# The shared tile of the next group done ahead of the second dense stage, and the routing weights spread through DRAM

**Profiler page.** How to read it: one execution, slowest core, us unless ns; L and a number is a source line. 1 busy time by engine, 2 the same in 40 slices (tenths; PEclk the granted TensorE clock), 3 DMA queues, 4 the chain that set the end, 5 groups by cost and what they waited for, 6 DMA issues and landing times.

```text
span 942.5 us, 12343 instructions
## 1 busy us (share of the span) xinstructions
PE 868.8 (92%) x3936; PEld 706.6 (75%) x3936; DVE 763.0 (81%) x1695; ACT 419.4 (45%) x716; POOL 382.2 (41%) x665
## 2 busy tenths in 40 slices
PE   5366469989999999999999999999999999999998
PEld 4256357867888888888888888888788888888776
DVE  6767978769788897988979889798897988877663
ACT  3273334544445444454444544445444454443431
POOL 8889686354342343423334244242442424110000
PEclk9587869999999999999999999999999999999999
DMA  6865432127344353443525435254362533321302
GB/s 164 177 155 138 142 81 49 44 68 164 93 113 130 73 150 83 122 121 80 150 66 143 121 74 155 59 150 112 80 154 66 147 97 93 104 64 53 89 13 75
DMA packets 74904, 99.22 MB, mean 105 GB/s; under 512 B 44083, under 2 KB 44083, under 8 KB 69840
## 3 DMA queue, kind: packets, MB, share of 16 engines
q1 hardware_dynamic: 49080, 89.01, 37.0%
q0 software_dynamic: 25760, 9.42, 5.0%
HBM read 55.06 MB, written 25.60 MB: 86 GB/s over the span
## 4 chain that ended last, share of the span: by engine, by line
PE 81%; DVE 7%; POOL 5%; issue 4%; DMA 1%; SPq 1%; ACT 0%; POOLq 0%; DVEq 0%
PE ps L1512 27%; PE ps L1550 22%; PE ps L1474 22%; PE ps L1543 4%; POOL x_tile L449 2%; PE ps L1569 2%; PE ps L1402 1%; SPq L345 1%; PE ps L1480 1%; PE ps L1558 1%; DVE z_tile L1058 1%; DVE blocks L1070 1%; PE ps L1448 1%; DVE same L880 1%; DVE st L1049 1%
## 5 line engine op out<-in xcount | busy, mean ns | idle before, releaser
L510 POOL TENSOR_TENSOR sc<-st 125x4 f32<-125x4 f32 x40 | 8.4, 211 | 343.4 <-DVE st L1049 188.4
L1550 PE MATMUL ps<-w_lo,h_hi 128*125 128x512 f32 x320 | 126.3, 395 | 0.0
L1550 PE MATMUL ps<-w_hi,h_hi 128*125 128x512 f32 x320 | 126.0, 394 | 0.0
L1550 PE MATMUL ps<-w_hi,h_lo 128*125 128x512 f32 x320 | 126.0, 394 | 0.0
L1512 PE MATMUL ps<-xT_hi,w_hi 128*128 128x500 f32 x380 | 108.2, 398 | 4.9 <-issue 3.1
L1117 DVE TENSOR_TENSOR x_tile<-ps,x_tile 125x512 f32<-125x512 f32 x80 | 54.3, 682 | 70.9 <-PE ps L1550 69.1
L536 POOL DMA_INDIRECT u_tile<-edge_sums,table_row x76 | 98.9, 1302 | 29.7 <-issue 21.2
L680 ACT ACTIVATE xn_tile<-x_tile,sc 125x512 f32<-125x512 f32 x80 | 58.7, 806 | 107.3 <-POOL sc L563 95.8
L1512 PE MATMUL ps<-xT_hi,w_lo 128*128 128x500 f32 x380 | 102.9, 393 | 0.0
L717 ACT ACTIVATE h_hi<-hid 128x500 fp32r<-128x500 f32 x80 | 48.5, 626 | 121.9 <-DVE hid L1122 121.9
L1512 PE MATMUL ps<-xT_lo,w_hi 128*128 128x500 f32 x380 | 101.3, 388 | 0.0
(11 more groups left out here) (215 smaller groups left out, 1779.1 us busy)
## 6 DMA issues: line engine op xcount, KB each, us to landing
xn_tile<-blocks SPq DMA_DIRECT2D x304, 64.0 KB, 2.0
x_tile<-in_x SPq DMA_DIRECT2D x20, 896.0 KB
z_tile<-blocks SPq DMA_DIRECT2D x272, 64.0 KB
out<-x_tile SPq DMA_DIRECT2D x19, 896.0 KB
edge_sums<-sums SPq DMA_DIRECT2D x4, 672.0 KB
x_tile<-in_x SPq DMA_DIRECT2D x20, 104.0 KB
out<-x_tile SPq DMA_DIRECT2D x19, 104.0 KB
edge_sums<-sums SPq DMA_DIRECT2D x4, 448.0 KB
```

The lines of the kernel that those rows point to most:

```text
L1550: op = t.matmul(ps[0:P, ffn2_bank(g, j), :], lhs[:, m, j * P:(j + 1) * P], rhs[:, m, :], start=False, stop=m == MC - 1 and n == 2)
```

**Timings so far.**

| what | value |
|---|---|
| median of 3 runs | 943.82 us (943.24 to 944.71) |
| the profiled execution | 944.22 us, span 942.5 us |
| TensorE matmul (PE) busy | 868.8 us, 92% |
| weight loads (PEld) busy | 706.6 us, 75% |
| VectorE (DVE) busy | 763.0 us, 81% |
| ScalarE (ACT) busy | 419.4 us, 45% |
| GpSimd (POOL) busy | 382.2 us, 41% |
| chain that ended last | PE 81%, DVE 7%, POOL 5%, issue 4%, DMA 1% |
| granted TensorE clock, mean | 0.96 of full speed |
| moves `xn_tile<-blocks` | 304 DMAs of 64 KB, 2.0 us from issue to landing |

**Computes.**

```
x = x + relu(segment_sum(norm * (layernorm(x) @ W.T + b)[row], col))   # edges and self loops
n = layernorm(x)
gate_probs = softmax(n @ gate_w.T)
top_v, top_i = top_k(gate_probs, 4); top_v = softmax(top_v)
combine = einsum('tk,tke->te', top_v, one_hot(top_i, 16))
routed = sum over e of combine[:, e:e+1] * (gelu(n @ re_w1[e] + re_b1[e]) @ re_w2[e] + re_b2[e])
shared = mean over j of (gelu(n @ se_w1[j] + se_b1[j]) @ se_w2[j] + se_b2[j])
out = x + routed + shared
```

**Patch.** The tile of logits and shared experts of group g+1 is computed between the graph product of group g+2 and the second dense stage of group g, and the gate of group g+1 is worked out during that second stage. The four spreading matmuls and their constant matrix are gone: ScalarE copies the turned weights to `logits_f`, a DMA writes them to a tensor in DRAM, and four DMAs read them back, each row to 32 partitions, into `u_tile`, the buffer that the edge rows of a later group are fetched into afterwards. PSUM banks, and the order of work on every engine and on the DMA queue, are arranged anew. Cut to its core:

```diff
+    weights = nc.dram_tensor("routing_weights", [G * E, GN], F32, kind="Internal").ap()
...
+        def gnn_bank(g, j):
+            return j if g < 2 else [4, 5, 6, 0][j]
...
         def ffn1_bank(g, m):
-            return [1, 0, 2, 3, 0][m] if g == G - 1 else (m + 1) % (MC + 1)
...
+            return [0, 1, 2, 3, 4 if g == 0 else 1][m]
...
+        FFN2_BANK = [2, 3, 4, 5]
+        TR = [5, 6]
...
+            def write_weights(g):
+                sp.wait_ge(comb_copied, g + 1)
+                sp.dma_start(weights[g * E:(g + 1) * E, :], logits_f[0:E, :]).then_inc(weights_out, 16)
+            def spread_weights(g):
+                sp.wait_ge(weights_out, 16 * (g + 1))
+                sp.wait_ge(z_ready, J * min(max(g + 3, 4), G))
+                a = 128 // F
+                for m in range(MC):
+                    rows = weights[g * E + m * a:g * E + (m + 1) * a, :]
+                    sp.dma_start(u_tile[:, m, 0:GN], rows.unsqueeze(1).to_broadcast((a, F, GN))).then_inc(weights_in[m], 16)
...
             def body(g):
-                if g == 0:
-                    move_x(1)
-                if 1 <= g and g + XS - 1 < G:
+                ahead = 6 if g < G - 2 else 16
+                if g + 1 < G:
+                    move_x(g + 1, 0, ahead)
+                write_weights(g)
+                if g < G - 2:
+                    move_x(g + 1, 6, 11)
+                spread_weights(g)
+                if g < G - 2:
+                    move_x(g + 1, 11, 16)
+                if g >= 1:
+                    store(g - 1)
+                if g >= 1 and g + XS - 1 < G:
                     load(g + XS - 1)
                 if g + 3 < G:
                     move_z(g + 3)
-                if g + 2 < G:
-                    move_x(g + 2)
-                if g < G - 1:
-                    store(g)
             first()
...
             def body(g):
                 if g + 3 < G:
                     ln1(g + 3)
-                if g == 0:
-                    ln2(2)
-                if g + 4 < G:
-                    fetch(g + 4)
-                if 0 < g < G - 2:
+                if g >= 1 and g + 3 < G:
+                    pool.wait_ge(weighed, J * (g + 1))
+                    fetch(g + 3)
+                if g + 2 < G:
                     ln2(g + 2)
...
                 after(act, lg_turned, g)
+                after(act, weights_out, 16 * g)
                 sc.activation(logits_f[:, :], ps[:, ffn1_bank(g, MC), 0:GN], ACT.Copy).then_inc(act_done, 1)
...
             def copy_shared(g):
                 act.wait_ge(act_done, 6 * g + 2)
-                if g == G - 1:
-                    act.wait_ge(ffn2_done, J * g)
+                after(act, ffn2_done, J * g)
                 sc.activation(h_lo[SH0:128, MC, :], hid[SH0:128, MC, :], ACT.Copy)
                 sc.activation(h_hi[SH0:128, MC, :], hid[SH0:128, MC, :], ACT.Copy).then_inc(h_hi_ok, 1)
+            def comb_copy(g):
+                act.wait_ge(comb_turned, g + 1)
+                sc.activation(logits_f[0:E, :], ps[0:E, SMALL, 0:GN], ACT.Copy).then_inc(comb_copied, 1)
             def comb_high(g):
-                act.wait_ge(comb_turned, g + 1)
...
             def body(g):
-                logits(g)
-                gelu_shared(g)
+                comb_copy(g)
                 copy_shared(g)
+                comb_high(g)
+                if g == G - 2:
+                    x_high(g + 1)
                 gelu(g, 0)
-                if g == 0:
-                    z_hi(2, 0)
-                    z_hi(2, 1)
-                tanh(g, 0)
                 gelu(g, 1)
-                if g == 0:
-                    z_hi(2, 2)
-                    z_hi(2, 3)
-                tanh(g, 1)
-                if g == 0:
-                    scale2(1)
-                elif g + 3 < G:
+                if g + 3 < G:
                     scale1(g + 3)
                 gelu(g, 2)
-                gelu(g, 3)
-                comb_high(g)
                 h_high(g, 0)
                 h_high(g, 1)
+                gelu(g, 3)
+                if g < G - 2:
+                    x_high(g + 1)
                 h_high(g, 2)
                 h_high(g, 3)
-                if g == 0:
-                    scale1(3)
                 if g + 1 < G:
-                    x_high(g + 1)
+                    logits(g + 1)
+                    gelu_shared(g + 1)
+                    tanh(g + 1, 0)
                 if g + 2 < G:
                     scale2(g + 2)
+                if g + 1 < G:
+                    tanh(g + 1, 1)
                 if g + 3 < G:
                     z_high(g + 3)
...
             def weigh(g, m):
                 dve.wait_ge(act_done, 6 * g + 3 + m)
-                dve.wait_ge(spread, J * g + m + 1)
-                v.tensor_tensor(hid[:, m, :], ps[:, SPREAD[m % 2], 0:GN], hid[:, m, :], ALU.mult).then_inc(weighed, 1)
+                dve.wait_ge(weights_in[m], 16 * (g + 1))
+                v.tensor_tensor(hid[:, m, :], u_tile[:, m, 0:GN], hid[:, m, :], ALU.mult).then_inc(weighed, 1)
...
             def body(g):
+                shared_low(g)
+                comb_low(g)
+                if g == G - 2:
+                    x_rest(g + 1)
+                if g + 2 < G:
+                    z_rest(g + 2)
                 if g + 3 < G:
                     stats1(g + 3)
-                gate_probs(g)
-                if g == 0:
-                    z_low(2, 0)
-                    z_low(2, 1)
-                shared_low(g)
-                if g == 0:
-                    z_low(2, 2)
-                    z_low(2, 3)
-                gate_combine(g)
-                if g == 0:
-                    x_turn(1)
-                elif g + 3 < G:
-                    add_edges(g + 3)
-                    z_turn(g + 3)
-                comb_low(g)
-                if g + 2 < G:
-                    residual1(g + 2, 0)
-                weigh(g, 0)
-                weigh(g, 1)
-                h_low(g, 0)
-                h_low(g, 1)
-                if g + 2 < G:
-                    residual1(g + 2, 1)
-                weigh(g, 2)
-                weigh(g, 3)
-                if g + 2 < G:
-                    residual1(g + 2, 2)
-                h_low(g, 2)
-                h_low(g, 3)
-                if g + 2 < G:
-                    residual1(g + 2, 3)
-                if g == 0:
-                    add_edges(3)
-                    z_turn(3)
-                residual2(g, 0)
-                if g + 1 < G:
-                    x_rest(g + 1)
-                residual2(g, 1)
-                if 0 < g < G - 2:
-                    x_turn(g + 2)
-                residual2(g, 2)
-                residual2(g, 3)
-                if g == 0:
-                    x_turn(2)
-                if g + 3 < G:
-                    z_rest(g + 3)
                 weigh(g, 0)
                 weigh(g, 1)
                 h_low(g, 0)
                 h_low(g, 1)
                 weigh(g, 2)
+                if g + 2 < G:
+                    residual1(g + 2, 0)
                 weigh(g, 3)
                 h_low(g, 2)
+                if g < G - 2:
+                    x_rest(g + 1)
                 h_low(g, 3)
+                if g + 2 < G:
+                    for j in range(1, J):
+                        residual1(g + 2, j)
+                if g + 1 < G:
+                    gate_probs(g + 1)
+                if g + 3 < G:
+                    add_edges(g + 3)
                 residual2(g, 0)
+                if g + 3 < G:
+                    z_turn(g + 3)
+                if g + 1 < G:
+                    gate_combine(g + 1)
+                if g == G - 3:
+                    x_turn(g + 2)
                 residual2(g, 1)
                 residual2(g, 2)
                 residual2(g, 3)
+                if g < G - 3:
+                    x_turn(g + 2)
             first()
+            start()
+            for g in range(1, G):
                 body(g)
         @block.tensor
...
             def ffn1_wait(g, m):
-                pos = (m + 1) % (MC + 1)
-                if pos == 0:
+                if m == MC:
                     pe.wait_ge(xT_lo_ok, xT_parts(g))
+                    after(pe, act_done, 6 * (g - 1) + 4)
+                elif g == 0:
+                    pe.wait_ge(x1_done, J + m + 1)
+                elif m == 0 and g + 1 < G:
+                    pe.wait_ge(x1_done, J * (g + 2))
+                elif m == 0:
+                    pe.wait_ge(act_done, 6 * (g - 1) + 3)
+                elif m == 1:
+                    pe.wait_ge(act_done, 6 * g + 2)
+                else:
+                    pe.wait_ge(out_ready, J * (g - 1) + m - 1)
...
+            def ffn2_start(g, j):
+                if j < 2:
+                    pe.wait_ge(act_done, 6 * g + 5 + j)
+                elif g + 2 < G:
+                    pe.wait_ge(x1_done, J * (g + 2) + j - 1)
...
-            def spread_comb(g, m):
-                if m == 0:
-                    pe.wait_ge(h_lo_ok, 6 * g + 2)
```

(254 more changed lines are left out.)

144 lines of the change are left out of this document (12 added, 132 removed).

**After the run.** The kernel now needs 35.5% more time.

The changed kernel took 1278.85 us (median of 4 runs, 1277.71 to 1279.93) beside 943.68 us: ratio 1.3549, 95% interval 1.3526 to 1.3573. The profiled execution took 1279.93 us, its span was 1278.1 us. The forecast was slower, 1070 us with a range of 990 to 1115; the time lies far above it.

A forecast was written before the change was run, and what follows sets the result against it. TensorE was taken to bound the kernel before, at 39.5 us a group; afterwards a loop of about 45 us plus 2 to 3. About 16 groups times 8 us is 128, less a few for matmuls: 1070 us, range 990 to 1115.

The forecast's parts named there:

- Step 1: TensorE, kernel before: it bounds each 39.5 us group; removing four spreading matmuls saves 0.9 us a group, 18 over twenty.
- Step 2: Shared buffer of turned blocks: the early shared tile needs its input some 16 us earlier, closing a loop of 47 to 48 us.
- Step 3: DMA queue: sixteen moves, 10.0 us, plus 2.5 for the weights' write and four spreads, and 2 us of landing.
- Step 4: After the moves land: high part copied 2.2 us, last low part 0.6, then the shared tile's twelve matmuls 2.8.
- the allowance: 2 to 3 us a group added because weighing, the fetch of edge rows and VectorE's low part come late.
- The first part: From the shared tile's end through gate, edge rows, z turned and moved, to normalised rows turned on VectorE: 24.5 us.
- the parts: High part copied in 2.2 us and last low part in 0.6, between the moves' landing and the shared tile.
- the two moves in a row: Moving z, 10.0 us and 2 of landing, then the sixteen moves of normalised rows, 10.0 us, through one buffer.

**Why the direction was right and the size wrong.**

**Main cause.** The larger part of the 335 us is the routing weights' way through DRAM, which the prediction had priced as a detail. Put alone into the untouched old order, with a buffer of its own, it took the kernel from 944.9 to 1182.7 us, 238 of the 335. About half of that is the shape of the four DMAs that spread the weights: each reads 4 rows of 2 KB and repeats them over 32 partitions. With the same bytes read from 16 rows (each row written four times) the time fell from 1182.7 to 1071.7 us in the old order (111 us), from 1278.9 to 1149.4 in the changed one (129 us), and from 1320.6 to 1232.2 (88 us) in a third, in which the shared tile stood behind the second dense stage. (1149.4, 1320.6 and the 1152.1 below are single runs, the others medians of four.)

The runs can be set in one row from the kernel before to the changed one: weights through DRAM from 16 rows, own buffer, old order, 127 us more (1071.7); the new order of all engines, 64 more (1135.7); one buffer shared with the edge rows, 14 more (1149.4); 4 rows, not 16, 129 more (1278.9). The shares depend on the order of the steps. In the new order, reading nothing back at all gave 1152.1 us, no less than reading from 16 rows; the 208 us above the kernel before that remain there belong to the new order, the write and the waits on the shared buffer together.

**Step 1, TensorE bounds the kernel before, and four matmuls a group are worth 0.9 us: the bound was right, and the gain could not show.** In the kernel before, one group looked like this (busy time of PE, PEld, DVE, ACT and POOL, then granted clock, DMA share and GB/s):

```profile
400.00:439.50 39.50, 39.50 (x177) 32.09 (x176) 34.07 (x77) 18.50 (x32) 14.53 (x30) 1.00 0.44 112
```

After, TensorE is busy 74% of the span, and in the nine experiments 74% to 85%, so what four matmuls are worth was never measured.

**Step 2, the early shared tile closes a loop through the one buffer of turned blocks: right for the changed kernel, its length too short.** The chain after reads as forecast: edge rows added, z turned, z moved, normalised rows turned and moved, high and low parts, shared tile. From the end of a shared tile (551.6 us, the start of the z moves less the 9.1 us measured in the next group) the rows were turned after 23.3 us; forecast was 24.5. The loop took 57.6 us in the trace (between two of ScalarE's copies of the logits, one a group), not 47 to 48. It was not the only loop: with the spreads left out, a group still took 52.7 us on average, on a chain through the weighing and the fetch of edge rows into the shared buffer, for which the prediction had added 2 to 3 us. So with the spreads at no cost the time, 1152.1 us, would still lie above the range.

**Step 3, "the weights' write and four spreads among them, an estimated 2.5 us more, and 2 us of landing": this step failed.** Sixteen moves with the spreads among them were priced at 14.5 us from first issue to last landing. They took 23.7 (574.93 to 598.58): the queue stood 2.6 us longer at the first move behind the spreads, and the last move landed after 8.5 us, not 2. The spreads were priced by their issue alone, with nothing for their bytes. In flight they left the 16 DMA engines busy for 0.33 of the time (93 GB/s); from 16 rows it was 0.92 (232 GB/s). The Trainium skill, "DMA: Bandwidth & Descriptors", section "Why a DMA increments its semaphore by 16 and not by 1", states that a DMA uses the largest number of engines up to 16 that divides the outermost dimension of both its sides. By that rule 4 rows against 128 partitions make an estimated 4 engines, and 16 rows 16. The traces agree: most slices below stand at 0.1 to 0.2 in the changed kernel (4 of 16 is 0.25) and at 0.9 with 16 rows. The packet records show it too. The four reads are 512 packets of 2000 bytes; in the changed kernel four of them are under way at once for most of the time, and they took 12.9 us (583.8 to 596.7); with 16 rows it is mostly 14 to 17 at once, and they took 4.4 us (587.1 to 591.5). A single packet was no slower from 4 rows (0.09 us on average, with 16 rows 0.12), so it is the number of packets at once that differs, and not the reading of the same rows again. Why the queue stands at the first move behind the spreads is not shown. The DMA view of the two kernels while the spreads fly, 40 slices, busy tenths of the 16 engines, first after the change, then with 16 rows:

```profile
DMA  7058002112223012222012112222222692594494
```

```profile
DMA  9302771006979899989999898999999999999999
```

**Step 4, 2.8 us from the moves' landing to the shared tile and 2.8 us for it: both too small.** They took 6.0 and 5.2 us. The low part stands in VectorE's order behind the late weighing; the 2 to 3 us that the forecast added for lateness cover most of that. The tile's matmuls run at half clock. The stretches of the changed kernel before the tile, during it and after it, in the same columns:

```profile
598.50:604.50 6.00, 0.00 (x0) 0.00 (x0) 3.11 (x7) 3.26 (x7) 5.08 (x4) 0.56 0.50 142
604.60:609.80 5.20, 5.20 (x13) 4.21 (x14) 4.35 (x7) 0.00 (x0) 2.29 (x6) 0.53 0.62 94
610.30:622.00 11.70, 11.70 (x54) 9.45 (x53) 9.52 (x34) 4.12 (x8) 2.04 (x6) 1.00 0.08 18
```

TensorE had idled for 10.4 us; twelve matmuls then took 5.2 us at a clock of 0.53, about the lower level of 1.2 GHz, and the stretch after them was at 1.00. The Trainium skill, "TensorE: Matmul & The Clock Gate", section "What's actually happening", says that the throttled state is the default and that activity releases it; these rows agree.

**The sum of the misses.** 44.6 us were counted for the loop, before the allowance. The first part came out 1.2 us shorter, moves and spreads 9.2 longer, the parts 3.2 longer, the tile 2.4 longer: 58.2 us, and the copies of the logits at the two ends of this group stand 58.3 apart (551.54 to 609.82), those of the next 57.6. From the first of the twenty copies to the last it is 736.0 us before and 1066.7 after: 331 of the 335 us.

**What the experiments corrected.** After the result I first held the order alone for the cause. That fell: with the old order kept, weights through DRAM even from 16 rows cost 127 us. Weighing then began 8.3 us after the turned weights were copied and not 3.7, as these rows show, first of the kernel before and then of that run:

```profile
422.55 0.58 ACT L760 ACTIVATE h_hi<-ps 48x500 fp32r<-48x500 f32 x1 [1.15 <-PE ps L1558]
426.29 1.25 DVE L1122 TENSOR_TENSOR hid<-ps,hid 128x500 f32<-128x500 f32 x2
```

```profile
558.33 0.56 ACT L781 ACTIVATE h_hi<-ps 48x500 fp32r<-48x500 f32 x1
566.60 0.68 DVE L1143 TENSOR_TENSOR hid<-w_tile,hid 128x500 f32<-128x500 f32 x1 [4.92 <-DMA w_tile<-routing_weights]
```

The second dense stage waited for it and restarted at half rate (six matmuls in 2.92 us, later twelve in 2.83): 45.6 us a group on average (410.0 to 865.8). I next held the shared buffer for the second cause; a buffer of its own gave back only some 14 us (1149.4 to 1135.7, the first a single run). Taking the first norm's statistics ahead of the wait for the z moves gave 18 more (1117.3), and the two moves in a row are what then bounds a group. Two attempts to put the shared tile back behind the second dense stage ended at 1232.2 us, and with an own buffer at 1161.8, on chains of their own, so they do not show what the place of the tile is worth. Not tried is the new order with the spreads done by matmuls, so the price of the order with nothing else changed stays open.

**What to carry to other kernels.**

Price a DMA by when its last byte lands and by how many of the 16 engines its outermost dimension lets it use, not by its issue: here 4 rows against 16 were worth 88 to 129 us. What follows in the same queue can wait behind it, as the last move did for 8.5 us. Before four cheap matmuls are traded for a round trip through DRAM, measure how long the consumer can wait: here four matmuls were priced at 0.9 us a group, and the round trip in the old order cost 127 us over 20 groups, 6.4 us each, even in its wide form. Where a stage is pulled ahead, follow its input back through every shared buffer and in-order queue until the loop closes, and add the half-clock restart of TensorE after each wait.

**What the runs showed of the hardware that was not expected.**

- Four broadcast reads of 250 KB, from 4 rows each, had landed 6.1 to 14.9 us after the first was issued (582.44; the weighings began at 588.52 and 597.33), and the last of the 64 KB moves behind them landed 8.5 us after its issue, not 2. From 16 rows two had landed 3.3 and 4.4 us after the first issue (585.83; 589.16 and 590.22), and the last packet of all four was through after 5.7.
- The queue itself stops: the first move issued behind the narrow spreads held SyncE's queue 3.24 us, where its neighbours take 0.59. In the old order with narrow spreads it is the same: the twelve moves behind them take 10.86 us of the queue, and 7.58 behind spreads from 16 rows.
- A write of 31 KB to DRAM landed 1.8 us after its issue (median of 20 in the changed kernel); written fourfold, 125 KB, it took 3.0 to 3.5 us (medians of two kernels).
